# A feed-forward stage in pairs of batches, and one-hots made in the recurrent stage

## The chip, the cores and the metric

The kernel runs on one core of a Trainium2 chip. The time is that of one execution on the device, in microseconds (us). The kernel before took 943.0 us, the median of three runs (941.91 to 944.06). The kernel has four phases that follow each other behind barriers over all engines; this change touches the end of the first, the whole second and the start of the third.

## The reference, cut to what matters

The input x has 4 batches (B) of 256 tokens (S) and 256 channels (D). Four layers are added to it one after the other:

```python
x = x + l0_ffn(top_k_mask(side * cond * softmax(x)))      # the mask holds zeros and ones
x = x + l1_ffn(causal_conv(x, taps=cond, bias=b))         # four taps
x = x + l2_soft_moe(gru(cond, x))                         # 256 steps, state 4 x 256
x = x + l3_sparse_moe(attend_and_normalise(x))

def l0_ffn(x): return gelu(x @ W0.T + bias0) @ W1.T + bias1          # 256 -> 1024 -> 256, float16 results
def l1_ffn(x): return bitlinear(gelu_tanh(bitlinear(x, w1)), w2)     # 256 -> 1024 -> 256
def bitlinear(x, w):
    scale = 127 / clip(max(abs(x), axis=-1), 1e-5)        # one per token
    xq = clip(round(x * scale), -128, 127) / scale
    return xq @ ternary(w).T                              # weights round to -1, 0, 1 times a step
# l3: weighted = deltas * sigmoid(importance) for 8 experts and 2048 positions mask_idx
#     rows, cols = mask_idx // 256, mask_idx % 256: each value is added at (row, col) of a 256 x 256 matrix
```

## The kernel before

The first phase (`phase_topk`) makes the mask `k.picked` and prepares weights: W0 and W1 become a float16 high and a float16 low part (`low_part` on VectorE), `k.gated` holds the sparse values of the last layer, `k.bscale` the inverse steps of the ternary weights. The row and column number of each sparse position are computed from `idx` there.

The second phase (`phase_ffns`) does the first two layers batch by batch, 256 tokens each, channels on the partitions. Every engine has its own program, and semaphores order them. Helpers of TensorE: `widen` (L621 on, product L635: 8 groups of 4 products into banks 0 and 1, gelu by ScalarE at L744), `narrow` (L647), `to_tokens` (L660: transposes of x1 and of the convolution), `up` (L674 transposes quantised tokens, L684 widens them), `down` (L699, L705), `to_channels` (L714). VectorE adds the residual (L801, L804), convolves (L810, L814), quantises (L818 to L846) and adds the result (L854); ScalarE carries everything from PSUM to SBUF (L749, L755, L763, L768) and does the second gelu (L771). Rounding adds MAGIC in float32 and a second VectorE operation takes it off again and makes bfloat16 (L833, L846), so transposes are of bfloat16. `passes` sets the order: the widening of batch b+1, the tokens of b, `down(b-1)` with the narrowing of b+1 between its halves, `up(b)`; batches 1 and 2 run in a loop. GpSimd makes 32 one-hots of 128 x 256 meanwhile (L788), 16 of columns and 16 of rows, and copies results to `k.x2_tok` (L793).

The third phase (`phase_gru`) has 256 steps. In each, TensorE multiplies the state (L1050), ScalarE and VectorE make the next one by scans (L1188, L1191, L1192) and a subtraction, L1195, which gives the low float16 part of the state and increments `lo`; TensorE waits for it in the middle of a step. Two products of another kind are spread over the steps (L1095): one-hot of columns by `values`, which GpSimd makes from the one-hot of rows and the gated value (L963). Two values make a pair, used in two steps; pairs 0 to 15 are expert 0, one position chunk each. GpSimd's wait for `lo` (AHEAD = 6) keeps it a few values ahead and starts each just behind L1195.

## Time and profile before

| what | us |
|---|---|
| median of three timed runs | 943.0 |
| profiled execution | 943.25 |
| its span, first to last instruction | 941.3 |
| selection | 0 to 110.1 |
| feed-forward | 110.1 to 206.9 |
| recurrence | 206.9 to about 640 |

Over the span TensorE is busy 833.9 us (89%), VectorE 561.3, ScalarE 397.3, GpSimd 225.0. A busy time in the table of an engine counts overlapping instructions once; PE is TensorE, PEld its weight loads, DVE VectorE, ACT ScalarE, POOL GpSimd. A duration of a matmul row runs from its start to a modelled end, so a row of several holds the length of the pipeline once. "Idle before" names what ended the idle time of that engine.

### The profile page before, as it was taken

The page shows a single profiled execution, that of the slowest core. Times are in us where ns is not written, and L with a number is a line of the kernel's source. Part 1 is how long each engine was busy: PE and PEld are TensorE (multiplying, and loading weights), DVE is VectorE, ACT ScalarE, POOL GpSimd, SP SyncE. Part 2 cuts the span into 40 slices and gives each one's busy share as a digit, 9 for nine tenths or more (in the row PEclk, how much of TensorE's full clock was granted, in tenths as well). Part 3 has the DMA queues.
Part 4 walks back from the last instruction along what each step waited for, and adds up shares of the span by engine and source line. Part 5 has one row for each costly group of instructions (what it writes and reads, how often), then busy time and mean ns, then how long its engine had stood idle before and what let it go on. Part 6 is the DMA issues. An engine that isn't in the chain of part 4 may idle for free. (4 is left out here: it accounts for less than half of the span.)

```text
span 941.3 us, 32188 instructions
## 1 busy us (share of the span) xinstructions
PE 833.9 (89%) x13149; PEld 613.5 (65%) x13149; DVE 561.3 (60%) x2124; ACT 397.3 (42%) x1699; POOL 225.0 (24%) x413
## 2 busy tenths in 40 slices
PE   3678778639999999999999999985699998988998
PEld 2566556428787778878788788863266575665754
DVE  6999887645565544444444444447565657565587
ACT  3777556343333333333333333334436354544321
POOL 3000393003222366623222232236200000000100
PEclk9999799675555555555555555555799999999999
DMA  8500000000000000000000000003000000000000
GB/s 259 214 0 1 1 0 1 1 12 3 3 3 3 4 3 3 3 4 3 3 3 3 3 3 3 4 2 129 1 1 1 2 1 1 1 2 1 2 23 23
DMA packets 10584, 17.26 MB, mean 18 GB/s; under 512 B 2984, under 2 KB 8344, under 8 KB 10008
## 3 DMA queue, kind: packets, MB, share of 16 engines
q1 hardware_dynamic: 10456, 15.44, 5.0%
q8 instruction: 94, 1.54, 0.7%
q14 instruction: 34, 0.28, 0.1%
HBM read 14.39 MB, written 1.05 MB: 16 GB/s over the span
## 5 line engine op out<-in xcount | busy, mean ns | idle before, releaser
L1050 PEld LDWEIGHTS psum<-parts,w_hh_parts 128*128 128x128 f16 x8192 | 240.3, 104 | 89.0 <-DVE parts L1191 88.8
L1050 PE MATMUL psum<-parts,w_hh_parts 128*128 128x4 f16 (+1 forms) x8192 | 260.3, 168 | 3.5 <-DVE parts L1191 3.1
L963 POOL TENSOR_SCALAR values<-hot,gated_parts 128x256 f16<-128x256 f16 x256 | 122.3, 478 | 272.3 <-DVE parts L1195 248.8
L1095 PE MATMUL psum<-values,hot 128*128 128x256 f16 x512 | 169.7, 435 | 0.0
L1120 ACT ACTIVATE r_gate<-psum 128x8 f32<-128x8 f32 x256 | 46.3, 181 | 238.9 <-PE psum L1050 238.9
L1188 DVE TENSOR_TENSOR_SCAN n_in<-r_gate,psum 128x24 f32<-128x24 f32 x256 | 52.0, 203 | 134.4 <-ACT r_gate L1120 134.3
L1191 DVE TENSOR_TENSOR_SCAN parts<-k_gate,steps 128x24 f16<-128x24 f32 x256 | 53.2, 208 | 82.4 <-ACT steps L1127 82.4
L1020 PE MATMUL psum<-x_parts,w_ih_parts 128*128 128x64 f16 x576 | 90.1, 321 | 0.0
L1095 PEld LDWEIGHTS psum<-values,hot 128*128 128x128 f16 x512 | 75.5, 181 | 0.0
L1412 POOL TENSOR_TENSOR x_chan<-mu_lo,x_chan 128x256 f16<-128x256 f32 x8 | 5.1, 668 | 251.4 <-ACT x_chan L1811 251.4
L365 PE MATMUL psum<-hit,ones_bf 128*128 128x64 bf16 x1024 | 48.7, 198 | 18.2 <-DVE hit L495 18.2
L1125 ACT ACTIVATE k_gate<-psum 128x8 f32<-128x8 f32 x256 | 46.1, 180 | 37.5 <-PE psum L1050 0.2
L365 PEld LDWEIGHTS psum<-hit,ones_bf 128*128 128x128 bf16 x1024 | 37.9, 101 | 28.9 <-DVE hit L495 24.0
L1475 PE MATMUL psum<-hot,tok_w 128*128 128x512 f16 x192 | 46.0, 391 | 11.8 <-DVE tok_w L1926 6.9
L1127 ACT ACTIVATE steps<-n_in 128x8 f32<-128x8 f32 x256 | 53.0, 207 | 0.5 <-DVE n_in L1188 0.5
L1123 ACT ACTIVATE steps<-steps 128x8 f32<-128x8 f32 x255 | 52.8, 207 | 0.0
L1195 DVE TENSOR_TENSOR parts<-steps,parts 128x8 f16<-128x8 f32 x255 | 45.0, 177 | 8.9
L1438 PE MATMUL psum<-mu_hi,x_chan 128*128 128x512 f16 x128 | 44.6, 399 | 4.9 <-DVE x_chan L1892 2.7
L1611 PE MATMUL psum<-w_cat,x_chan 128*128 128x512 f16 (+1 forms) x240 | 48.0, 358 | 0.0
L1020 PEld LDWEIGHTS psum<-x_parts,w_ih_parts 128*128 128x128 f16 x576 | 46.6, 133 | 0.0
L1192 DVE TENSOR_TENSOR_SCAN steps<-k_gate,steps 128x24 f32<-128x24 f32 x256 | 46.4, 181 | 0.0
L1537 PE MATMUL psum<-slot_out,mu_unit 128*128 128x256 f16 x384 | 46.0, 280 | 0.0
(342 smaller groups left out, 1328.9 us busy)
## 6 DMA issues: line engine op xcount, KB each, us to landing
w<-in_w_dram SPq DMA_DIRECT2D x2, 1024.0 KB, 10.9
mu_unit<-in_mu_dram SPq DMA_DIRECT2D x1, 2048.0 KB, 14.7
bw<-in_bw_dram SPq DMA_DIRECT2D x2, 1024.0 KB, 18.1
moe_w<-in_moe_w_dram SPq DMA_DIRECT2D x2, 1024.0 KB, 6.1
x_tok<-in_x_dram SPq DMA_DIRECT2D x4, 256.0 KB, 4.8
x_chan<-in_x_chan_dram SPq DMA_DIRECT2D x1, 1024.0 KB, 8.7
out_dram<-junk SPq DMA_DIRECT2D x8, 128.0 KB, 1.7
w_ih<-in_w_ih_dram SPq DMA_DIRECT2D x1, 768.0 KB, 7.0
```

Source lines behind the costliest of these rows:

```text
L365: t = pe.matmul(bank[COUNT_BANK[b]][:, 0:TALLY], ones_bf[:, :], hit[:, b, n * TALLY:(n + 1) * TALLY], start=(n == 0), stop=(n == KC * S // ...
L963: pool.tensor_scalar(values[:, pair % RING, part, :], k.hot[:, 1, n, :], gated_parts[:, part, n, e:e + 1], 0.0, ALU.mult, ALU.add).then_in ...
L1020: pe.matmul(gate(q, m, c), w_ih[:, u, c, m * P:(m + 1) * P], x_parts[:, v, c, :].rearrange("p (b t) -> p b t", b=B)[:, :, blk * BLK:(blk + ...
L1050: return pe.matmul(out, w, state, start=False, stop=last, skip_group_check=True)
L1095: p = pe.matmul(bank[4 + c][:, 0:D], k.hot[:, 0, n, c * P:(c + 1) * P], values[:, pair % RING, part, :], start=(n == 0 and part == 0), sto ...
L1120: act.activation(r_gate[:, :, 2], bank[R_BANK[q]][:, j * GC:(j + 1) * GC], ACT.Sigmoid, scale=HSC ** -2).then_inc(s["r"], 1)
L1123: act.activation(steps[:, t, :, 1], steps[:, t, :, 2], ACT.Copy, scale=-1.0)
L1127: act.activation(steps[:, t, :, 0], n_in[:, :, 2], ACT.Tanh, scale=HSC ** -2).then_inc(s["n"], 1)
L1188: dve.tensor_tensor_scan(flat(n_in[:, :, :]), flat(r_gate[:, :, :]), bank[N_BANK[q]][:, 3 * j * GC:3 * (j + 1) * GC], 0.0, ALU.mult, ALU.a ...
L1191: dve.tensor_tensor_scan(flat(parts[:, :, :]), flat(k_gate[:, :, :]), flat(steps[:, t, :, :]), 0.0, ALU.mult, ALU.add).then_inc(s["hi"], 1)
L1192: dve.tensor_tensor_scan(flat(steps[:, t + 1, :, :]), flat(k_gate[:, :, :]), flat(steps[:, t, :, :]), 0.0, ALU.mult, ALU.add).then_inc(s[" ...
L1611: t = pe.matmul(bank[MAIN_BANK[n]][:, 0:w], y_parts[:, u, i, c, :], k.w_cat[:, v, c, n * 2 * D:n * 2 * D + w], start=(c == 0 and p == 0), ...
```

## The change

- The feed-forward stage works on two batches at a time (512 columns) where it can. Order of the first layer on TensorE: both widenings, then the narrowings. All loops are written out, no GpSimd work is left in the stage.
- MAGIC is taken off by ScalarE when it copies the transposes, so these are of float32 (hidden: 16 per batch in 4 groups instead of 16 in 2). The first tap of the convolution goes to ScalarE, and so does the last step of the ternary weights.
- `low_part(1)`, the clamp of `mu_inv` and the row, column and iota numbers move from the first phase to VectorE in the second.
- The one-hots are made by GpSimd inside the recurrence, two ahead of the first value of each of the first 16 pairs.

```diff
# phase_topk, VectorE: removed from its start and its end
-            c1.mark(dve.tensor_scalar(row_i[:, :], idx[:, :], 8, None, ALU.logical_shift_right))
-            c1.mark(dve.tensor_scalar(col_i[:, :], idx[:, :], D - 1, None, ALU.bitwise_and))
...
-            dve.tensor_copy(k.iota_f[:, :], iota_i[:, :]).then_inc(s_idx, 1)
...
-            c1.mark(dve.tensor_scalar(k.mu_inv[:, :], k.mu_inv[:, :], 1e-12 / MSC, None, ALU.max))
...
-            low_part(1, w1, k.w1_parts)
# phase_ffns, TensorE
+            def widen(hp, fs):
+                for f in fs:
+                    n = FC * hp + f
+                    if n >= 2:
+                        pe.wait_ge(s["gelu0"], n - 1)
+                    for c in range(KC):
+                        for part in range(2):
+                            t = pe.matmul(bank[f % 2][:, :], k.w0_parts[:, part, c, f * P:(f + 1) * P], k.picked[:, c, hp * NTOK:(hp + 1) * NTOK],
+                                          start=(c == 0 and part == 0), stop=(c == KC - 1 and part == 1))
+                    t.then_inc(s["l0_sum"], 1)
+
+            def narrow(hp, c):
+                pe.wait_ge(s["setup"], 1)
+                pe.wait_ge(s["gelu0"], FC * hp + FC)
+                if hp:
+                    pe.wait_ge(s["e16"], c + 1)
...
+            def to_tokens(b):
+                if b >= 2:
+                    pe.wait_ge(s["hact"], 8)
+                    pe.wait_ge(s["ch"], b - 1)
+                pe.wait_ge(s["x1"], KC * (b // HP) + KC)
...
+                pe.wait_ge(s["conv"], KC * (b // HP) + KC)
...
+            def up(b):
+                pe.wait_ge(s["rnd"], 2 * b + 2)
...
+                pe.wait_ge(s["q1"], b + 1)
+                for j in range(2):
+                    for half in range(2):
+                        n = 4 * b + 2 * j + half
+                        if n >= 2:
+                            pe.wait_ge(s["hact"], n - 1)
+                        for c in range(KC):
+                            t = pe.matmul(bank[6 + half][:, :], q_chan[:, b % 2, KC * j + c, :], k.q1[:, c, half * 512:(half + 1) * 512], start=(c == 0), stop=(c == KC - 1))
+                        t.then_inc(s["h"], 1)
+
+            def down(b):
+                for j in range(2):
+                    pe.wait_ge(s["rnd1"], 2 * b + j + 1)
+                    for half in range(2):
+                        n = 4 * b + 2 * j + half
+                        if n >= 2:
+                            pe.wait_ge(s["q2"], n - 1)
...
+                        for f in range(4):
+                            t = pe.transpose(bank[half][:, f * P:(f + 1) * P], hid1[:, b % 2, j, (4 * half + f) * P:(4 * half + f + 1) * P], k.ident[:, :])
+                        t.then_inc(s["t3"], 1)
+                pe.wait_ge(s["tern16"], 2)
+                for j in range(2):
+                    pe.wait_ge(s["q2"], 4 * b + 2 * j + 2)
+                    for f in range(FC):
+                        t = pe.matmul(bank[4 + b % 2][:, j * D:(j + 1) * D], hq_chan[:, b % 2, j, f, :], k.q2[:, f, :], start=(f == 0), stop=(f == FC - 1))
+                t.then_inc(s["o"], 1)
...
+            widen(0, range(FC))
+            widen(1, range(FC))
+            narrow(0, 0)
+            narrow(0, 1)
+            narrow(1, 0)
+            to_tokens(0)
+            to_tokens(1)
+            narrow(1, 1)
+            up(0)
+            up(1)
+            down(0)
+            down(1)
+            to_channels(0)
+            to_channels(1)
+            to_tokens(2)
+            to_tokens(3)
+            up(2)
+            up(3)
+            down(2)
+            to_channels(2)
+            down(3)
+            to_channels(3)
# ScalarE
+            gelus(0)
+            gelus(1)
+            ternary_out(0, k.q1)
+            ternary_out(1, k.q2)
+            act.wait_ge(s["setup"], 2)
+            first_tap(0)
+            tokens_out(0)
+            tokens_out(1)
+            first_tap(1)
+            hidden(0)
+            hidden(1)
+            hidden_out(0)
+            hidden_out(1)
+            channels_out(0)
+            channels_out(1)
+            tokens_out(2)
+            tokens_out(3)
+            hidden(2)
+            hidden(3)
+            hidden_out(2)
+            channels_out(2)
+            hidden_out(3)
+            channels_out(3)
# VectorE, after low_part(1), the ternary weights and the row, column and iota numbers
+            residual(0)
+            dve.wait_ge(s["setup"], 2)
+            convolve(0)
+            quantise_in(0)
+            quantise_in(1)
+            residual(1)
+            convolve(1)
+            quantise_hidden(0)
+            quantise_hidden(1)
+            result(0)
+            result(1)
+            quantise_in(2)
+            quantise_in(3)
+            ch.mark(dve.tensor_scalar(k.mu_inv[:, :], k.mu_inv[:, :], 1e-12 / MSC, None, ALU.max))
+            quantise_hidden(2)
+            quantise_hidden(3)
+            result(2)
+            result(3)
# phase_gru, GpSimd, in value(i)
+                if e == 0 and part == 0:
+                    for a, at in ((1, k.row_f), (0, k.col_f)):
+                        pool.tensor_scalar(k.hot[:, a, n, :], k.iota_f[:, :], at[:, n:n + 1], None, ALU.is_equal).then_inc(s["hot"], 1)
+                    pool.wait_ge(s["hot"], 2 * n + 1)
# phase_gru, TensorE, ahead of the product of a pair
+                if e == 0:
+                    pe.wait_ge(s["hot"], 2 * n + 2)
```

The helpers in words: `hidden(b)` copies `q_chan` and does four gelus of 512 columns (banks 6 and 7 in turn), `hidden_out(b)` four copies of 512 columns (banks 0 and 1 in turn), `first_tap` one scaled copy per channel chunk, `tokens_out` and `channels_out` one copy each, all on ScalarE. `residual`, `convolve`, `quantise_in`, `quantise_hidden` and `result` are the VectorE helpers of before, `residual` and `convolve` for 512 columns.

## Rows read from the trace of the kernel before

**Rows 1.** windows by stage: PE, PEld, DVE, ACT, POOL busy, granted clock, DMA share, GB/s:
```profile
110.10:206.90 96.80, 69.61 (x480) 48.80 (x480) 66.83 (x139) 48.36 (x82) 40.82 (x40) 0.80 0.00 1
```

**Rows 2.** groups of 110 to 207 us: busy and mean, idle before and who ended it:
```profile
L749 ACT ACTIVATE hq_chan<-psum 128x1024 bf16<-128x1024 bf16 x8 | 8.2, 1023 | 16.4 <-PE psum L699 16.4
...
L771 ACT ACTIVATE hid<-psum,dequant 128x512 f32<-128x512 f32 x16 | 10.1, 683 | 7.1 <-PE psum L684 7.1
...
L771 ACT ACT_TABLE_LOAD x3 | 3.8, 1283 | 0.1
...
L763 ACT ACTIVATE x_tok<-psum 128x512 f32<-128x512 f32 (+1 forms) x4 | 2.4, 598 | 0.5 <-PE psum L660 0.4
...
L839 DVE TENSOR_REDUCE amax<-hid 128x1 f32<-128x1024 f32 x8 | 9.5, 1211 | 5.0 <-ACT hid L771 5.0
...
L843 DVE TENSOR_SCALAR rnd<-hid,qmul 128x1024 f32<-128x1024 f32 x8 | 6.0, 788 | 0.1
```

**Rows 3.** windows inside the feed-forward stage, columns as in Rows 1:
```profile
108.10:114.80 6.70, 4.63 (x22) 2.85 (x23) 5.33 (x6) 3.17 (x5) 4.62 (x2) 0.50 0.02 4
...
114.90:138.70 23.80, 18.06 (x144) 12.95 (x142) 21.14 (x42) 12.96 (x24) 23.80 (x22) 1.00 0.00 0
...
173.00:189.90 16.90, 11.55 (x53) 7.20 (x52) 10.34 (x25) 4.95 (x8) 0.80 (x2) 0.50 0.00 1
```

**Rows 4.** timeline, start: start, duration, instruction, idle before and its releaser:
```profile
9.93 1.23 DVE L452 SCALAR_TENSOR_TENSOR x_tok<-x_tok,row_scale,outer 128x256 f32<-128x256 f32 x2 [2.00 <-POOL outer L281]
```

**Rows 5.** timeline, end of the selection and first feed-forward product:
```profile
105.82 0.29 DVE L570 TENSOR_TENSOR gated<-psum,imp 128x128 f32<-128x128 f32 x1 [0.29 <-PE psum L381]
...
106.77 2.27 DVE L552 SCALAR_TENSOR_TENSOR w_parts<-w,w_parts 128x2048 f16<-128x2048 f32 x1
...
110.17 1.23 PE L635 MATMUL psum<-picked,w_parts 128*128 128x256 f16 x5 [4.07 <-PEq L86]
```

**Rows 6.** timeline, TensorE groups at 2.4 GHz (149.95) and at 1.2 GHz:
```profile
149.95 1.04 PE L684 MATMUL psum<-q,q_chan 128*128 128x512 bf16 x4 [0.48 <-ACT q_chan L768]
...
177.27 1.06 PE L660 MATMUL psum<-ident,conv 128*128 128x128 f32 x4
...
181.81 1.89 PE L705 MATMUL psum<-q,hq_chan 128*128 128x256 bf16 x8 [1.12 <-ACT hq_chan L749]
...
188.24 1.87 PE L684 MATMUL psum<-q,q_chan 128*128 128x512 bf16 x4 [0.48 <-ACT q_chan L768]
```

**Rows 7.** timeline, quantising a batch and convolving the next, VectorE:
```profile
143.26 0.69 DVE L827 TENSOR_REDUCE amax<-psum 128x2 f32<-128x512 f32 x1 [1.18 <-PE psum L660]
...
145.09 0.88 DVE L830 TENSOR_SCALAR rnd<-psum,qmul 128x256 f32<-128x256 f32 x2
...
152.01 2.46 DVE L814 SCALAR_TENSOR_TENSOR conv<-x_chan,cond_chan,conv 128x256 f32<-128x256 f32 x6
```

**Rows 8.** instructions of L788 and L804, ns min/median/max; timeline of first values:
```profile
L788 POOL TENSOR_SCALAR hot<-iota_f,row_f x16: 915/930/2212, 131.2 to 146.9; 128x256 f16<-128x256 f32 x16
...
L804 DVE TENSOR_TENSOR x_chan<-e,x_chan x8: 406/414/418, 121.2 to 170.8; 128x256 f32<-128x256 f16 x8
...
215.38 2.75 POOL L963 TENSOR_SCALAR values<-hot,gated_parts 128x256 f16<-128x256 f16 x6 [8.03 <-DVE gated_parts L1164]
...
218.57 0.38 PE L1095 MATMUL psum<-values,hot 128*128 128x256 f16 x2
```

**Rows 9.** timeline, one step of the recurrence with a GpSimd cast across it:
```profile
627.82 1.01 PE L1050 MATMUL psum<-parts,w_hh_parts 128*128 128x4 f16 x32 [0.17 <-DVE parts L1191]
...
629.29 0.64 POOL L987 CAST w_cat<-w_base 128x512 f16<-128x512 f32 x1
...
629.44 1.27 PE L1050 MATMUL psum<-parts,w_hh_parts 128*128 128x4 f16 x32 [0.17 <-DVE parts L1191]
...
629.52 0.45 DVE L1195 TENSOR_TENSOR parts<-steps,parts 128x8 f16<-128x8 f32 x1
...
631.41 0.18 DVE L1195 TENSOR_TENSOR parts<-steps,parts 128x8 f16<-128x8 f32 x1
```

More of the change, by code:

```diff
@@ L607, in phase_ffns @@
+        amax = sb("amax", [P, 2, B, 2])
+        qmul = sb("qmul", [P, 2, B, 2])
+        dequant = sb("dequant", [P, 2, B, 2])
+        rnd = sb("rnd", [P, 2, 2, D])
+        q_chan = sb("q_chan", [P, 2, 2 * KC, P], BF16)
+        hid1 = sb("hid1", [P, 2, 2, FF])
+        hq_chan = sb("hq_chan", [P, 2, 2, FC, P], BF16)
         s = {n: k.sem("ff_" + n) for n in
-             "l0a gelu0 l0b e16 x1 tern conv cv t1 x1tok q1 t2 q1t h hact q2 t3 q2t o x2 t4 x2t hot quant1 quant2 pad rnd x2copy".split()}
+             "l0_sum gelu0 setup e16 x1 tap cv conv t1x t1c x1tok rnd t2 q1 h hact rnd1 t3 q2 o x2 t4 ch tern tern16 chain".split()}
@@ new lines, in first_tap, with tokens_out @@
+            def first_tap(hp):
+                for c in range(KC):
+                    act.wait_ge(s["x1"], KC * hp + c + 1)
+                    act.activation(pair(conv, c, hp), pair(x1_chan, c, hp)[:, :, 0:S], ACT.Identity, bias=k.conv_b[:, c:c + 1], scale=k.cond_chan[:, c, 0:1]).then_inc(s["tap"], 1)
+            def tokens_out(b):
+                act.wait_ge(s["t1x"], b + 1)
+                act.activation(k.x2_tok[:, 2 * b:2 * b + 2, :], bank[6 + b % 2][:, :].rearrange("p (j d) -> p j d", j=2), ACT.Copy).then_inc(s["x1tok"], 1)
@@ L776, in _ @@
[L776 to L793 removed]
+                act.wait_ge(s["t4"], b + 1)
@@ L932, in phase_gru @@
         s = {n: k.sem("gru_" + n) for n in
-             "init w_hi w_lo up x_hi x_lo bias load wcat gated r_sum n_sum z_sum r n n_in hi state lo val pair half sparse_hi sparse_out base inv unit mu_hi mu_lo".split()}
+             "hot init w_hi w_lo up x_hi x_lo bias load wcat gated r_sum n_sum z_sum r n n_in hi state lo val pair half sparse_hi sparse_out base inv unit mu_hi mu_lo".split()}
         block = ctx.enter_context(nc.Block())
```

352 lines of the change are left out of this document (116 added, 236 removed).

## The prediction

> **What bounds the kernel now.** I read the stages first, then the chain inside the one that is rebuilt. The windows by stage [rows 1] cut out the feed-forward stage, 110.1 to 206.9 us, between selection and recurrence. In it TensorE is busy 69.6 of 96.8 us, VectorE 66.8, ScalarE 48.4: no engine is full, so hand-overs and the order set its end. The groups there [rows 2] show it: ScalarE's copy of transposes (L749) waited 16.4 us for TensorE. The windows inside the stage [rows 3] give the granted clock, which has two levels, 1.2 GHz (0.50) and 2.4 GHz (1.00): 0.50 until 114.8, 1.00 while widening and narrowing lie among the rest, 0.50 from 173.0 to 189.9, when only quantised products are left. In the recurrence the chain from one state to the next is what counts, 1.62 us a step (627.82 to 629.44 [rows 9]).
>
> **The change, part by part.**
>
> *Selection, start.* Five small VectorE operations (row, column and iota) leave. VectorE stood idle 2.00 us behind them until GpSimd's `outer` was in [rows 4], so they hide behind it: 0.
>
> *Selection, end* [rows 5]. `low_part(1)`, 2.27 us, is the last work of the phase and the first product of the next phase came 1.13 us after its end (109.04 to 110.17). It moves into the next phase, whose VectorE has nothing due for 20 us. The clamp of `mu_inv` (1.23 us) also moves, but `gated` waited for TensorE at 105.82 anyway: 0. The phase ends where `low_part(1)` began, at 106.77, or some 0.1 later: **-2.2 us**. Bounds: 0, if the barrier waits for something else, to -2.3.
>
> *Feed-forward.* I lay the new order out by hand from 0 = first product. Durations: four 512-column products span 1.04 us at 2.4 GHz, 1.87 at 1.2; four fp32 transposes 1.06 at 1.2 [rows 6]. The span holds one pipeline length of about 0.17 and then doubles with the clock's half, so one product of 512 columns costs 0.22 or 0.43 and the four transposes span 0.60 at 2.4. ScalarE: gelu over 512 0.68, copy over 512 0.60, table load 1.28; VectorE: reduction over 1024 1.21, `rnd` over 1024 0.79 with its tail, 0.71 apart [rows 2]. Quantising a batch of tokens, from the reduction (143.26) to the last `rnd` (145.09 + 0.88), took 2.7 [rows 7]. No row has a convolution step over 512; six over 256 took 2.46 beside an idle GpSimd [rows 7], 0.41 each, and 2048 of that operation 2.27 [rows 5], so 0.68. `e16` from PSUM: the reduction of 512 took 0.69 [rows 7], I take 0.75, and for the residual add 0.68. Hand-overs are 0.05 each.
> - *Widening.* Two groups alternate over two banks, so a pair costs 1.04 + 0.68 + 0.09 = 1.81 us; at 1.2 GHz TensorE alone is 2 x 1.71 = 3.42. All sixteen groups: 14.5, plus 0.3 for the table load and 1.8 because the clock starts low (it was 0.50 for the first 4.6 us [rows 3]; the new stage starts denser): 16.6.
> - *Narrowing*: 16 x 0.216 = 3.5 each, three in a row: 20.1, 23.5, 27.0. `hid0` for both pairs exists, nothing is waited for. After the second sum (23.7) come `e16` 0.75, residual 0.68, first tap on ScalarE 0.60 and six steps of 0.68: convolution ready at 29.4, its transposes at 30.05, with 1.9 us of TensorE idle. Fourth narrowing until 34.6.
> - *VectorE* quantises batches 0 and 1 (2.65 each) to 35.4, adds the second residual to 38.3, convolves to 42.4. ScalarE has `first_tap(1)` ahead of `hidden(0)`: queued behind it are the copy of `q_chan` and eight gelus, and TensorE waits for these from 35.1. So `q_chan` is out at 39.55, and with the table load the first gelu starts at 40.85. This wait is new.
> - *Up 0 and 1* (from here two numbers, the clock at 2.4 and at 1.2 GHz): two banks again, per pair of gelus 0.60 or 1.02 (two products) + 0.68 + 0.09 = 1.37 or 1.79, near TensorE's own 1.71: four gelus of batch 0 end at 43.6 or 44.1; transposes 0.60, `q_chan` 0.60, first products 0.60, four gelus more: 47.6 or 49.2. *Quantise hidden*, each 2 x 1.21 + 0.75 (its small operations) + 1.42 = 4.6, the first starts with gelu 2, the second's last reduction after gelu 8: ends 51.6 or 52.6. *Down 0, 1*: eight hand-overs of transposes and copies, 0.65 each ((0.60 + 0.60 + 0.09)/2) or some 0.87 at 1.2 GHz, and eight products of 256 behind them (1.89 at 1.2 [rows 6], 1.04 at 2.4). Batch 0: copies until 50.2 or 52.8, output 51.2 or 54.6. Batch 1 can only follow in TensorE's queue: copies 54.2 or 58.7, output 55.2 or 60.5, result 0.96 more: 56.2 or 61.5.
> - *Tokens 2 and 3* only follow `to_channels(1)` and `channels_out`, four groups of transposes; then the same chain again: conversions 57.9 or 64.1, quantised to 63.2 or 69.4, gelus end 69.2 or 77.2, hidden quantised 73.6 or 80.6. Result 2 is behind `quantise_hidden(3)` on VectorE, and `to_channels(2)` stands in TensorE's queue ahead of `down(3)`: 75.1 or 84.2. Then transposes of `down(3)`, its four copies (3.2 or 4.1), products, result 0.96, transposes, copy 0.60: 81.6 or 92.9.
> The stage was 110.17 to 206.86, 96.7 us. Between 81.6 (clock up after the start) and 92.9 (1.2 GHz from 35 on) I take 90.0, because the nearest row, the stretch with quantised products alone, had 0.50 throughout [rows 3]: **-6.7 us**. Bounds: -15.1 and -3.8.
>
> *Recurrence.* The 32 one-hots leave a stage where GpSimd was hidden and join the first 32 steps. One takes 0.93 us (median of the second sixteen), six values 2.75 [rows 8]: 2 x 0.93 + 2 x 0.47 = 2.8 us a pair of steps, against 2 x 1.62. GpSimd starts at 215.38, so pair 0 is ready at 218.2; TensorE took it at 218.57 [rows 8]. No product waits. But the values stood just behind VectorE's `parts` subtraction (L1195), and GpSimd will now run over it. Where GpSimd did that once, at 629.52, L1195 took 0.45 instead of 0.18 (as at 631.41), until just behind the end of GpSimd's cast (629.93), and from one L1195 to the next passed 1.89 us for 1.62 [rows 9]: the whole 0.27 came from L1195, none from the scans. How long a one-hot would hold L1195 no row shows. From below: the nearest is the residual add, also of two inputs, which took 406 to 418 ns in all eight cases, the first ones (from 121.2) while one-hots ran on without a break to 147 [rows 8]: 0. From above: held for the rest of whichever GpSimd operation runs. GpSimd starts six values ahead and runs without a break until the wait for `lo` holds it; it gains 1.2 us a pair once steps are 2.0 long, so some ten steps pass that way, each with (1.86/2.8) x 0.47 + (0.94/2.8) x 0.24 = 0.39 us of waiting; then some eight pairs start right behind an L1195, so that the next one, 1.46 us on, falls into the second one-hot (0.93 to 1.87) and waits 0.4: 3.9 + 3.3 = 7.2. I take **+1.0**, near the residual add. The Trainium skill (SBUF — State Buffer, Who interferes with whom) states that a VectorE operation with two inputs in SBUF and a GpSimd operation that reads SBUF exclude each other, the later one blocked until the other has ended. By that rule the trace agrees at 629.52 and not in the residual adds, and the recurrence would pay the upper bound.
>
> *Sum*, on the profiled execution: 943.25 (span 941.3) - 2.2 - 6.7 + 1.0 = 935.4. The median of the three timed runs is 943.0, 0.25 lower, which I neglect: I predict **935.4 us**, its own range 929 to 940.
>
> **Rivals.**
> - *A, GpSimd takes back the gain.* Every `parts` subtraction of the first steps waits out the one-hot: 943.25 - 2.2 - 6.7 + 7.2 = 941.6, no change. For it: 629.52 [rows 9]. Against: the residual adds. 11%.
> - *B, the clock stays up.* Bursts are longer with pairs (eight 512-column products in a row per batch), so 2.4 GHz is kept after 35: stage 81.6, total 943.25 - 2.2 - 15.1 + 1.0 = 926.9. For it: 1.00 where work was mixed [rows 3]. Against: 0.50 from 173.0 to 189.9, where TensorE was busy 11.55 of 16.9 us. 20%.
> - *C, slower: the clock stays at 1.2 GHz through widening and narrowing.* Sixteen groups then cost 27.4 (+10.8), four narrowings 6.83 each; the second residual starts at 55.5 instead of 35.4. Stage 110, total 943.25 - 2.2 + 13.4 + 1.0 = 955.5. It decides once this part loses 7.9 us, that is some 16 of its 35 us at 1.2. For it: the first 4.6 us were low. Against: the same work, less dense, had 1.00 from 114.9 to 138.7. 9%.
> The change does what it says by its waits; I see no rival there.
>
> **How the numbers follow.** Forecast 60%, A 11, B 20, C 9. A measurement of this kernel can tell about 0.2%, 1.9 us. Forecast and B are faster, a sliver of the forecast's upper tail and A are the same: faster 0.80, same 0.11, slower 0.09. The range 926 to 943 takes in A and most of B.
>
> **What would show it.** First feed-forward product near 108.0; sixteen groups in 16 to 17 us; the first `q_chan` copy about 39.5 us after the start, behind the second first tap; stage length 88 to 93 with the clock at 0.50 in most of its second half (B: near 1.00, 82); steps 1 to 32 of the recurrence at 1.62 to 1.70 with L1195 mostly 0.18 (A: half of them over 0.3). Wrong would be a stage over 96, or TensorE waiting for `values` or `hot`.

## The result and the profile after

The kernel after took 929.74 us, the median of four runs (929.41 to 930.31), beside 943.21 us for the kernel before on the same chip: a ratio of 0.986, with a 95% interval of 0.984 to 0.988. So it is 13.5 us faster, where 7.9 were forecast. The span went from 941.3 to 928.6 us, by 12.7. Cutting both traces at the same instructions gives where these lie:

| stretch | before | after | moved | forecast |
|---|---|---|---|---|
| start to VectorE's product with `outer` | 9.93 | 10.42 | +0.5 | 0 |
| from there to the stage's first weight load | 100.2 | 98.1 | -2.1 | -2.2 |
| feed-forward stage, to the end of its last copy | 96.7 | 82.1 | -14.6 | -6.7 |
| from there to the first scan of `parts` | 12.1 | 12.1 | 0.0 | 0 |
| first 32 steps, scan to scan | 52.6 | 56.8 | +4.2 | +1.0 |
| steps 33 to 255 | 366.0 | 366.3 | +0.3 | 0 |
| from the last scan to the end | 303.7 | 302.8 | -1.0 | 0 |

Three things are left to explain: a stage that is 8 us shorter than forecast, a recurrence that pays four times what was forecast, and small shifts outside the change.

The windows of the kernel after, cut at its first product, its last gelu of the first layer, the end of the fourth narrowing and the two ends of the slow stretch, answer to [rows 1, 3]. The columns are the busy time of PE, PEld, DVE, ACT and POOL, the granted clock (1.00 is 2.4 GHz, 0.50 is 1.2), DMA share and GB/s.

```profile
108.53:125.10 16.57, 16.12 (x65) 5.58 (x66) 7.76 (x11) 11.48 (x16) 0.00 (x0) 0.90 0.00 1
125.10:142.80 17.70, 15.73 (x82) 8.12 (x81) 10.95 (x24) 7.10 (x7) 0.00 (x0) 1.00 0.00 0
142.80:156.60 13.80, 8.76 (x27) 3.06 (x25) 12.55 (x20) 8.80 (x12) 0.00 (x0) 0.63 0.01 1
156.60:190.70 34.10, 24.69 (x184) 18.10 (x182) 21.03 (x47) 18.67 (x33) 0.00 (x0) 1.00 0.00 0
```

The first layer keeps TensorE busy for 31.9 of 34.3 us. Then comes the one slow stretch, 10.2 us from 146.4 to 156.6, and after it the clock stands at 1.00 for all 34 us of quantised products. [Rows 3] had 0.50 for 16.9 us of such work in the kernel before. That is the difference on which the forecast and its rival B parted.

The slow stretch begins beside a hole on TensorE. The timeline of the kernel after around it: start, duration, instruction, idle before it and who ended that.

```profile
142.65 0.60 PE L647 MATMUL psum<-ident,rnd 128*128 128x128 f32 x4
...
147.35 3.80 PE L658 MATMUL psum<-q,q_chan 128*128 128x512 bf16 x8 [4.10 <-ACT q_chan L736]
150.94 1.06 PE L647 MATMUL psum<-ident,rnd 128*128 128x128 f32 x4
...
144.53 0.81 ACT L726 ACTIVATE conv<-x_chan,conv_b,cond_chan 128x512 f32<-128x512 f32 x1 [4.96 <-DVE x_chan L792]
145.91 0.81 ACT L726 ACTIVATE conv<-x_chan,conv_b,cond_chan 128x512 f32<-128x512 f32 x1 [0.57 <-DVE x_chan L792]
146.63 0.57 ACT L736 ACTIVATE q_chan<-psum 128x512 bf16<-128x512 f32 x1
147.23 1.28 ACT L742 ACT_TABLE_LOAD   x1
148.52 1.42 ACT L742 ACTIVATE hid<-psum,dequant 128x512 f32<-128x512 f32 x2
```

TensorE has finished the transposes of the quantised tokens and waits 4.1 us for `q_chan`. ScalarE was idle for most of that time, but its copy is queued behind the two first taps of the second pair, which wait for VectorE's residual. This is the wait that the prediction called new; the copy ends 38.7 us after the first load, where it said 39.55. At 150.94 four fp32 transposes take 1.06 us, as at 1.2 GHz in [rows 6].

The end of the selection and the first product, same view, answer to [rows 5]:

```profile
107.17 0.17 DVE L568 RECIPROCAL bscale<-step_q 128x2 f32<-128x2 f32 x1
...
108.56 2.29 DVE L845 SCALAR_TENSOR_TENSOR w_parts<-w,w_parts 128x2048 f16<-128x2048 f32 x1 [1.22 <-PEq L86]
108.56 1.16 PE L611 MATMUL psum<-picked,w_parts 128*128 128x512 f16 x3 [1.97 <-PEq L86]
```

The low part of W1 (L845) now runs beside the first products, and the phase ends with the small reciprocal.

In the recurrence the one-hots and the scans meet. Two steps of the kernel after:

```profile
226.13 0.92 POOL L956 TENSOR_SCALAR hot<-iota_f,row_f 128x256 f16<-128x256 f32 x1 [0.73 <-DVE parts L1192]
226.62 0.20 DVE L1185 TENSOR_TENSOR_SCAN n_in<-r_gate,psum 128x24 f32<-128x24 f32 x1 [0.33 <-ACT r_gate L1117]
...
227.03 0.92 POOL L956 TENSOR_SCALAR hot<-iota_f,col_f 128x256 f16<-128x256 f32 x1
227.15 0.41 DVE L1188 TENSOR_TENSOR_SCAN parts<-k_gate,steps 128x24 f16<-128x24 f32 x1 [0.32 <-ACT steps L1124]
227.48 0.17 DVE L1189 TENSOR_TENSOR_SCAN steps<-k_gate,steps 128x24 f32<-128x24 f32 x1
227.61 0.93 PEld L1045 LDWEIGHTS psum<-parts,w_hh_parts 128*128 128x128 f16 x32 [0.53 <-DVE parts L1188]
...
228.98 0.21 DVE L1188 TENSOR_TENSOR_SCAN parts<-k_gate,steps 128x24 f16<-128x24 f32 x1 [0.32 <-ACT steps L1124]
```

The row one-hot starts just behind the subtraction and is harmless: the next scan (L1185) comes 0.49 us later and takes its 0.20. That scan has one input in PSUM, and it was never held, also where it began 0.18 us behind a one-hot (208.34 behind 208.16). All 256 of it took 202 to 204 ns:

```profile
L1185 DVE TENSOR_TENSOR_SCAN n_in<-r_gate,psum x256: 202/203/204, 202.3 to 625.3; 128x24 f32<-128x24 f32 x128
```

The column one-hot starts 0.12 us ahead of the scan of `parts` (L1188), which takes 0.41 us instead of 0.21, and TensorE waits 0.2 us longer for the state. From the ninth step to the 26th every second step is 1.83 us instead of 1.63; in the first eight, where GpSimd runs its six values and their one-hots without a break, steps are 1.78 to 2.35 us. Beside e10, which makes no one-hots there, the first eight steps lose 2.9 us in all and the steps from the ninth to the 26th 1.6. The last one-hot is made in step 26, and the loss ends there.

### The profile page after: what moved, and what is told of

Same layout as the page of the kernel before. It is cut to its first block and busy times, and to the rows that moved or that the text cites. A ratio compares the mean times of both kernels' runs of the same rounds, so it can differ in the third digit from the quotient of the medians.

```text
span 928.6 us, 31739 instructions
## 1 busy us (share of the span) xinstructions
PE 832.5 (90%) x13021; PEld 600.0 (65%) x13021; DVE 547.6 (59%) x2078; ACT 395.0 (43%) x1685; POOL 212.5 (23%) x405
## 5 line engine op out<-in xcount | busy, mean ns | idle before, releaser
L1185 DVE TENSOR_TENSOR_SCAN n_in<-r_gate,psum 128x24 f32<-128x24 f32 x256 | 52.0, 203 | 134.0 <-ACT r_gate L1117 133.9
L1188 DVE TENSOR_TENSOR_SCAN parts<-k_gate,steps 128x24 f16<-128x24 f32 x256 | 56.3, 220 | 82.7 <-ACT steps L1124 82.7
L366 PE MATMUL psum<-hit,ones_bf 128*128 128x64 bf16 x1024 | 48.8, 199 | 18.0 <-DVE hit L488 18.0
L1189 DVE TENSOR_TENSOR_SCAN steps<-k_gate,steps 128x24 f32<-128x24 f32 x256 | 47.4, 185 | 0.0
```

The costliest lines, as they stand in the source:

```text
L366: t = pe.matmul(bank[COUNT_BANK[b]][:, 0:TALLY], ones_bf[:, :], hit[:, b, n * TALLY:(n + 1) * TALLY], start=(n == 0), stop=(n == KC * S // ...
L1188: dve.tensor_tensor_scan(flat(parts[:, :, :]), flat(k_gate[:, :, :]), flat(steps[:, t, :, :]), 0.0, ALU.mult, ALU.add).then_inc(s["hi"], 1)
```

## The experiments

Each run was timed beside the kernel before on its chip; ratios are to that. "Stage" runs from the first weight load of the feed-forward stage to the end of its last copy, "32 steps" from the first scan of `parts` to the 33rd, both from the one profiled execution. Executions of one kernel differ by several microseconds (the kernel after in its second timing: 923.5 to 932.2), so causes are read from the stretches, one execution each, and only the versions from the medians.

| run | median (range) | ratio [interval] | stage | 32 steps |
|---|---|---|---|---|
| after | 929.74 (929.41-930.31) | 0.986 [0.984, 0.988] | 82.1 | 56.8 |
| e1 one-hots by GpSimd in the stage | 926.73 (925.98-930.7) | 0.985 [0.982, 0.988] | 82.9 | 52.2 |
| e2 one-hots by VectorE in the stage | 923.91 (922.07-926.14) | 0.981 [0.978, 0.983] | 81.2 | 52.3 |
| e3 a one-hot a step | 931.42 (930.52-931.99) | 0.989 [0.987, 0.991] | 82.2 | 56.8 |
| e4 before, one-hots in the recurrence | 944.33 (942.61-946.04) | 1.003 [1.001, 1.004] | 94.1 | 55.7 |
| e5 order pair by pair | 932.29 (931.81-933.18) | 0.991 [0.989, 0.993] | 85.5 | 57.0 |
| e6 taps behind gelus | 931.05 (927.08-931.9) | 0.990 [0.988, 0.992] | 83.4 | 56.4 |
| e7 hole filled | 928.47 (925.56-928.9) | 0.986 [0.983, 0.988] | 81.0 | 56.4 |
| e8 low part back | 932.54 (932.48-935.13) | 0.992 [0.990, 0.995] | 82.5 | 56.7 |
| e9 after again | 930.2 (923.5-932.2) | 0.985 [0.983, 0.988] | 82.1 | 56.8 |
| e10 as e2 again | 925.97 (923.83-927.79) | 0.982 [0.980, 0.984] | 81.2 | 52.3 |
| e11 e2 and the fill | 923.82 (922.36-926.64) | 0.980 [0.978, 0.982] | 82.0 | 52.5 |
| e12 e2 and fills in four places | 924.03 (917.95-924.99) | 0.978 [0.976, 0.981] | 80.0 | 52.2 |

### Where the recurrence loses its time

**e1**, the one-hots back to GpSimd in the feed-forward stage:

```diff
# feed-forward stage: the five idx/iota operations first on VectorE, and
+        def _(pool):
+            pool.wait_ge(s["chain"], 5)
+            for n in range(NSC):
+                for a, at in ((1, k.row_f), (0, k.col_f)):
+                    pool.tensor_scalar(k.hot[:, a, n, :], k.iota_f[:, :], at[:, n:n + 1], None, ALU.is_equal)...
# recurrence
-                if e == 0 and part == 0:
-                    for a, at in ((1, k.row_f), (0, k.col_f)):
-                        pool.tensor_scalar(k.hot[:, a, n, :], ...)
```

> The kernel after, with its 32 one-hots made by GpSimd in the feed-forward stage again (the row, column and iota numbers first on VectorE there), none in the recurrence. Theory H (in the recurrence the column one-hot, begun 0.13 us ahead of the scan of the parts, holds that scan: 0.41 us instead of 0.21, so a pair of steps takes 3.46 instead of 3.26, and the start-up of the first eight steps loses 2 us more): the first 32 steps fall back from 56.8 to about 52.6 us, -4.2. In the feed-forward stage 32 x 0.92 = 29.5 us of GpSimd then lie from about 110 to 140, beside the residual and convolution of VectorE: 0 to +3 there. Sum 925.5 to 928.7. Rival P (the recurrent stage is late for another reason, such as TensorE's new wait for the one-hots or the granted clock): the steps keep most of the 4.2 and the time is 929.7 or more.

The 32 steps fell from 56.8 to 52.2 us, shorter even than the 52.6 of the kernel before. Theory H holds, rival P falls. The stage, 82.9 us, pays 0.8, and 1.7 beside the 81.2 of e2. The timeline of e1, VectorE and GpSimd in the stage, shows what GpSimd does there:

```profile
109.90 2.28 DVE L858 SCALAR_TENSOR_TENSOR w_parts<-w,w_parts 128x2048 f16<-128x2048 f32 x1
...
130.19 0.91 DVE L799 TENSOR_TENSOR x_chan<-e,x_chan 128x512 f32<-128x512 f16 x1
...
134.14 5.45 DVE L810 SCALAR_TENSOR_TENSOR conv<-x_chan,cond_chan,conv 128x512 f32<-128x512 f32 x6
...
110.09 3.77 POOL L787 TENSOR_SCALAR hot<-iota_f,row_f 128x256 f16<-128x256 f32 x1 [95.79 <-DVE col_f L857]
...
112.14 1.47 DVE L848 TENSOR_SCALAR bw<-bw,bscale 128x2048 f32<-128x2048 f32 x1
...
113.84 2.75 POOL L787 TENSOR_SCALAR hot<-iota_f,col_f 128x256 f16<-128x256 f32 x1
...
141.80 0.42 DVE L818 TENSOR_SCALAR qmul<-qmul 128x2 f32<-128x2 f32 x1
```

It goes both ways. The first one-hot, begun 0.19 us behind VectorE's two-input operation L858, took 3.77 us instead of 0.92. Not all of that is L858's, which ended at 112.18, 1.7 us before the one-hot. From there on VectorE ran `tensor_scalar` operations with one large SBUF input (L848, L850), and the next two one-hots, which met only these, took 2.75 and 1.88 us. Small ones are held too: L818, a `tensor_scalar` of 128x2 that begins 0.53 us into a one-hot, took 0.42 us instead of 0.17 and ended 0.03 us behind the one-hot's end. So operations with one SBUF input can meet GpSimd as well. Later, one residual add took 0.91 us where the kernel after had 0.69, and the six convolution steps took 5.45 us from the first to the last; in the kernel after they took 4.36, a wait of 0.22 included.

**e4**, the kernel before with its one-hots in the recurrence, else unchanged:

> The kernel before with only one edit of the change: its one-hots are made in the recurrence, by GpSimd, as in the kernel after. Theory H: the first 32 steps take 56.8 instead of 52.6 us, +4.2, and the feed-forward stage, rid of 29.5 us of GpSimd, gains 0 to 2 us: 945.4 to 947.4. The prediction on record (+1.0, scans not stretched): 942 to 944.2. Rival P (the loss comes only with the new stage ahead of it, its clock or its buffers): 943.2 or less.

The 32 steps took 55.7 us, 3.1 more, and the run is slower than before, 1.003 [1.001, 1.004]. So the loss needs nothing of the new stage. The stage, without GpSimd's one-hots, took 94.1 us instead of 96.7; in the groups of VectorE's instructions its 24 convolution steps fell from 529 to 478 ns. So some of those 2.6 us, which the forecast did not list, came with the move of the one-hots; the clock fell at other places too, so that not all of it need be theirs (the mean granted clock of the stage was 0.84, before 0.80).

**e3**, each one-hot behind its own low part:

```diff
                     for a, at in ((1, k.row_f), (0, k.col_f)):
+                        if a == 0 and i >= AHEAD:
+                            pool.wait_ge(s["lo"], i - AHEAD + 3)
                         pool.tensor_scalar(k.hot[:, a, n, :], ...)
```

> The kernel after, but in the recurrence the column one-hot of a pair waits for the low part of the next step, so each of the two one-hots of a pair starts right behind a low part, 0.5 us ahead of the next scan and 1.0 us ahead of the scan of the parts; the two values follow the column one-hot and now straddle the scan of the parts. Theory H with values that hold nothing: the pair of steps falls to 3.26 us, 32 steps to 52.6 to 54, time 925.5 to 927. Theory H with values that hold as one-hots do: the values take the column one-hot's place ahead of the scan, nothing is won, 929.7. Rival P: 929.7 too, but then no scan is longer than 0.21 us.

Nothing was won: 56.8 us for the 32 steps. The column one-hot no longer touches the scan, but the values behind it do. From the timeline of e3:

```profile
225.15 0.42 DVE L1190 TENSOR_TENSOR_SCAN parts<-k_gate,steps 128x24 f16<-128x24 f32 x1 [0.33 <-ACT steps L1126]
...
225.70 0.31 DVE L1194 TENSOR_TENSOR parts<-steps,parts 128x8 f16<-128x8 f32 x1
...
224.13 0.93 POOL L958 TENSOR_SCALAR hot<-iota_f,col_f 128x256 f16<-128x256 f32 x1 [0.70 <-DVE parts L1194]
225.03 0.96 POOL L960 TENSOR_SCALAR values<-hot,gated_parts 128x256 f16<-128x256 f16 x2
```

The first value holds the scan (0.42), the second the subtraction (0.31 instead of 0.17). In a pair of steps the two values cost 0.34 us together, where the column one-hot cost 0.20. The equal totals are chance: in e3 the first nine steps lose 1.7 us against e10 and the later ones 2.8, in the kernel after 2.9 and 1.6. This is the second branch of what was expected: values hold as one-hots do. In this chain, what hurts is not the one-hot as such but a GpSimd operation started a moment before a short VectorE operation on two SBUF inputs. Three GpSimd pieces of 0.92 us cannot all start behind the subtractions of two steps.

**e2**, the one-hots on VectorE itself, where it is idle:

```diff
+            ch.wait()
+            for n in range(NSC):
+                for a, at in ((1, k.row_f), (0, k.col_f)):
+                    ch.mark(dve.tensor_scalar(k.hot[:, a, n, :], k.iota_f[:, :], at[:, n:n + 1], None, ALU.is_equal))
             dve.wait_ge(k.load_small, 64)
```

> The kernel after, with its 32 one-hots made by VectorE in the feed-forward stage, where it is idle from 116.4 to 128.7 us; none in the recurrence, none on GpSimd. One costs 0.3 us if it goes like the cast of 128x256 (0.29) and 0.48 if like the rounding of 128x256 out of PSUM: 32 x 0.3 = 9.6 us fit into the 12.2 us of idle time, 32 x 0.48 = 15.4 us would delay the first e16 by 3 us. Theory H: recurrence -4.2, stage 0 to +3: 925.5 to 928.7, the first the likelier. Rival P: recurrence as in the kernel after, 929.7 or more.

First and last of the 32 one-hots and what follows them, from the timeline of e2:

```profile
117.02 0.35 DVE L859 TENSOR_SCALAR hot<-iota_f,row_f 128x256 f16<-128x256 f32 x1
...
125.17 0.34 DVE L859 TENSOR_SCALAR hot<-iota_f,col_f 128x256 f16<-128x256 f32 x1
129.99 0.75 DVE L790 TENSOR_SCALAR e<-psum,bias 128x512 f16<-128x512 f32 x1 [4.48 <-PE psum L622]
```

One starts 0.26 us behind the other: 8.5 us for all, where GpSimd needs 29.4, and VectorE still waits 4.48 us for TensorE afterwards. In the groups of the first steps the scan of `parts` is at its old length; first the kernel after, then the same kernel as e2 in its second timing:

```profile
L1188 DVE TENSOR_TENSOR_SCAN parts<-k_gate,steps 128x24 f16<-128x24 f32 x33 | 9.8, 298 | 10.6 <-ACT steps L1124 10.6
L1189 DVE TENSOR_TENSOR_SCAN steps<-k_gate,steps 128x24 f32<-128x24 f32 x33 | 6.9, 210 | 0.0
...
L1192 DVE TENSOR_TENSOR parts<-steps,parts 128x8 f16<-128x8 f32 x33 | 6.4, 193 | 1.1
```

```profile
L1186 DVE TENSOR_TENSOR_SCAN parts<-k_gate,steps 128x24 f16<-128x24 f32 x33 | 6.9, 208 | 10.5 <-ACT steps L1122 10.5
...
L1187 DVE TENSOR_TENSOR_SCAN steps<-k_gate,steps 128x24 f32<-128x24 f32 x33 | 6.0, 183 | 0.0
L1190 DVE TENSOR_TENSOR parts<-steps,parts 128x8 f16<-128x8 f32 x33 | 5.8, 175 | 1.1
```

The mean scan of `parts` falls from 298 to 208 ns, the state's scan from 210 to 183, the subtraction from 193 to 175.

### What the clock costs in the stage

**e7**, the hole filled with products whose results nobody reads:

```diff
                 t.then_inc(s["t2"], 1)
+                if b == 0:
+                    for _ in range(19):
+                        pe.matmul(bank[1][:, :], k.w0_parts[:, 0, 0, 0:P], k.picked[:, 0, 0:NTOK], start=True, stop=True)
```

> The kernel after, with 19 products of 128x512 (into a bank that nobody reads, their results are left out of everything) on TensorE between the first transposes of the quantised tokens and the wait for q_chan, where it stands idle for 4.1 us: 19 x 0.216 = 4.1 us at 2.4 GHz, 8.2 at 1.2. Theory K: the granted clock stays at 1.0 through the stage from 112 on, the stretch of 0.5 from 146.4 to 156.6 is gone, and the eight widening products of each of batches 0 and 1, now 3.80 and 3.68 us, are bound by gelus alone: -0.5 to -1.5, 928.2 to 929.2. Rival W: the stretch of 0.5 comes all the same and nothing is won, 929.7; where it comes inside the fill, +2 to +4 (931.7 to 933.7).

The granted clock stayed at 1.00 from 111.5 to 169.5 us and the stage took 81.0 us, 1.1 less. That is one profile, and where the clock falls varies. So the fill was run again on top of e2, beside a second timing of the kernel after and of e2.

> The kernel after, unchanged, so that the versions sent with it are compared on the same chip and hour: 929.7 within 1.5 us.

> The kernel of the run with the one-hots on VectorE in the feed-forward stage, unchanged, beside the kernel after. Theory H: 4.5 us less than the kernel after of the same call (recurrence -4.5, stage within 1 us), 925.2 where that stands at 929.7.

> The one-hots on VectorE and the 19 filling products in TensorE's hole behind the first transposes of the quantised tokens. Theory K: the granted clock stays at 1.0 through that hole and the stage falls by about 1 us against the run without the fill (82.1 to 81.0 was seen with the fill alone), 924.2 where the kernel after stands at 929.7. Rival W (the one profile with the fill kept its clock by chance; in six profiles the fall came at different places): no difference, 925.2.

> As the run before it, with 7 more such products ahead of the first transposes of batch 2 (TensorE idle for 1.57 us there) and 4 behind those of batches 2 and 3 (0.89 and 1.03 us). Theory K: the short fall at 169.5 to 172.5 of the run with the first fill goes too; it held 2 us of work on the path, at most -0.5: 923.7 to 924.2. Rival F (the filling products stand ahead of work that is ready sooner than they end): +0.3 to +1.

The windows of e12, from the end of the fourth narrowing on:

```profile
143.00:156.60 13.60, 10.63 (x56) 5.17 (x56) 13.17 (x21) 9.91 (x15) 0.00 (x0) 1.00 0.00 0
156.60:188.80 32.20, 26.21 (x187) 18.15 (x186) 20.07 (x46) 17.00 (x30) 0.00 (x0) 1.00 0.00 1
```

and its timeline at the place of the hole:

```profile
143.31 4.26 PE L651 MATMUL psum<-picked,w_parts 128*128 128x512 f16 x19
147.79 0.81 PE L661 MATMUL psum<-q,q_chan 128*128 128x512 bf16 x3 [0.22 <-issue]
...
152.76 2.65 ACT L747 ACTIVATE hid<-psum,dequant 128x512 f32<-128x512 f32 x4 [0.89 <-PE psum L661]
```

In e12 the clock is 1.00 from 113 us to the end of the stage, and the stage takes 80.0 us. Its eighth gelu of the second layer ends 46.7 us after the first load, in the kernel after 48.8 us: the slow stretch of 10.2 us cost 2.0, and nearly all that the stage gained is there. In all nine profiles of the new stage without the fill the clock fell somewhere between 139 and 159 us, for 10.2 us in four of them (after, e3, e8, e9), for some 3 us once or twice in the other five; in the three with the fill it stayed at 1.00 from the fill on until 169.5 us or longer. In e11 it fell for 3 us at 139.5, ahead of the fill, and again at 170, and the stage took 82.0. So theory K is borne out for this hole and rival W is not. But the fill does not rule every fall, and why the same hole brought 10.2 us of slow clock in some profiles and 3 in others (e1, e2, e10) stays open.

In medians the fills are worth little: e10, e11 and e12 stand at 925.97, 923.82 and 924.03, with ranges that overlap. Against the kernel after timed beside them (930.2) e10 has 4.2 us less and e12 6.2. **The medians of e2, e11 and e12 (923.9, 923.8, 924.0) cannot be told apart; e12 has the shortest stage, and e2 does without dummy work.**

### Order and queues

**e5**, the order by pairs:

```diff
             widen(0, range(FC))
-            widen(1, range(FC))
             narrow(0, 0)
             narrow(0, 1)
+            widen(1, range(FC))
```

> The kernel after, but TensorE's order in the first layer is widening, narrowing of the first pair, then widening, narrowing of the second (both counts of the waits adjusted, nothing else moved). In the kernel after the first pair's last gelu is hidden behind the second widening; here TensorE waits for it (0.27 + 0.69 us, about 1.0), and ScalarE stands idle through the two narrowings of 3.4 us, so that its second eight gelus, the two conversions of ternary weights (3.70) and the first taps come 7.9 us later, while the second pair's narrowing starts 1 us later. Theory O: the first tap starts at 136.9 instead of 130.2, the convolution of the first pair is ready at about 142.5 instead of 137.8, and the stage ends 4 to 5 us later: 933.5 to 935. Rival O2 (VectorE has the first pair's residual early, and this makes up for it): 929.7 within 1 us. Rival O3 (the holes on TensorE take the granted clock down earlier): over 936.

The stage took 85.5 us, 3.4 more, a little under the 4 to 5 of theory O. The timeline of e5:

```profile
117.67 7.07 PE L622 MATMUL psum<-hid,w_parts 128*128 128x512 f16 x32 [0.87 <-ACT hid L717]
...
125.64 0.69 ACT L717 ACTIVATE hid<-psum,bias 128x512 f16<-128x512 f32 x1 [8.11 <-PE psum L611]
...
136.14 1.51 ACT L726 ACTIVATE conv<-x_chan,conv_b,cond_chan 128x512 f32<-128x512 f32 x2
...
141.17 0.66 PE L639 MATMUL psum<-ident,conv 128*128 128x128 f32 x4 [4.38 <-DVE conv L803]
```

TensorE waits 0.87 us for the eighth gelu, ScalarE then stands idle for 8.1 us through the two narrowings, and the first taps come only behind eight more gelus and the two conversions. So the convolution's transposes start 33.7 us after the first load instead of 29.3. "Both widenings, then both narrowings" is worth about these 3.4 us (the clock was low for twice some 3 us here and for 10.2 in the kernel after, which the difference includes) because the second widening covers the last gelus of the first, and ScalarE's queue runs through.

**e6**, the first taps of the second pair behind the gelus of batch 0:

```diff
-            first_tap(1)
             hidden(0)
+            first_tap(1)
             hidden(1)
# VectorE
             residual(1)
-            convolve(1)
             quantise_hidden(0)
+            convolve(1)
```

> The kernel after, but on ScalarE the copy of q_chan and the four gelus of batch 0 go ahead of the first taps of the second pair, and on VectorE the quantising of hidden batch 0 goes ahead of the convolution of the second pair. Theory Q (TensorE's wait of 4.1 us, from 143.3 to 147.35, is the queue of ScalarE: the copy stands behind two taps that wait for the residual): the copy runs at about 143.3 instead of 146.63, the first gelu at 145.2 instead of 148.52, and the hole shrinks to 1 us. Of the 3.3 us VectorE takes back what it has then in a row, the end of the convolution about 156: I take -1.5 in all, 928.2, between -3.3 and +1 (926.4 to 930.7). For the clock: theory K (the granted clock falls at 146.4 because TensorE stood in that hole) expects no stretch of 0.5 near there; rival W (it falls whatever TensorE does there) expects it as before.

The stage took 83.4 us, 1.3 more, where -3.3 to +1 were given; theory Q falls. From the timeline of e6:

```profile
145.69 0.60 ACT L736 ACTIVATE q_chan<-psum 128x512 bf16<-128x512 f32 x1 [4.93 <-PE psum L647]
...
147.60 2.65 ACT L742 ACTIVATE hid<-psum,dequant 128x512 f32<-128x512 f32 x4
...
153.60 4.06 DVE L803 SCALAR_TENSOR_TENSOR conv<-x_chan,cond_chan,conv 128x512 f32<-128x512 f32 x6
```

The hole on TensorE did shrink to 1.0 us. But the clock fell at 139.5 here, in the middle of the fourth narrowing, which then took 4.44 us instead of 3.62, so the first gelu starts 38.6 us after the first load, only 1.4 earlier. And the convolution now lies in front of `quantise_hidden(1)`, which ends 53.1 us after the first load instead of 52.2. A wait was moved from TensorE to VectorE. On the clock the run decides nothing: no 10 us stretch, but a short fall at 139.5 and another at 153.

**e8**, the low part of W1 back at the end of the selection:

> The kernel after, with only the low part of W1 (2.27 us on VectorE) moved back from the start of the feed-forward stage to the end of the selection. On record is 2.2 us for it. Theory S (it stood alone on the path, the stage's barrier waits for it, and in the stage it is hidden): +2.2, 931.9; the stage's first product comes 2.3 us later after VectorE's last operation of the selection than in the kernel after. Rival S2 (half of it hides behind what the barrier does anyway): +1.1. The start of the selection varies by its first loads (the product with outer started at 9.38 to 10.59 us in six profiles), so the distance between that product and the stage's first one is to be read, 98.1 us in the kernel after.

From the product with `outer` to the first weight load passed 100.1 us instead of 98.1: +2.0, theory S. The stage kept its length (82.5).

```profile
107.06 2.27 DVE L545 SCALAR_TENSOR_TENSOR w_parts<-w,w_parts 128x2048 f16<-128x2048 f32 x1
110.46 1.01 PE L612 MATMUL psum<-picked,w_parts 128*128 128x512 f16 x2 [4.07 <-PEq L86]
```

These two lines are of its timeline: nothing runs beside the low part, and the first product follows 1.13 us behind it, as in [rows 5].

## Why the prediction was right or wrong

- *Selection, start (0).* Right for the change. The product with `outer` came 0.5 us later, but in the two profiles with the old front it starts at 9.93 and 10.31 us, in the twelve with the new one at 9.38 to 10.93. With one and the same front it moves by more than this shift, so no effect of the edit is shown.
- *Selection, end (-2.2).* Right: -2.1, and 2.0 when undone (e8). Whole stretches do not show it so sharply: from `outer` to the first load the eleven profiles without the low part took 97.9 to 99.7 us. The end of the stretch does: from the reciprocal's end to the first load pass 3.3 us in the three profiles with the low part (before, e4, e8) and 1.2 in all eleven without.
- *Feed-forward (-6.7, came out at -14.6).* The chain laid out by hand held at nearly every milestone (us from the first load or product):

| milestone | forecast (2.4 / 1.2 GHz) | after |
|---|---|---|
| sixteen groups of the first layer | 16.6 | 16.5 |
| convolution ready | 29.4 | 29.2 |
| first gelu of the second layer | 40.85 | 40.0 |
| eighth gelu ends | 47.6 / 49.2 | 48.8 |
| batches 2 and 3 quantised | 63.2 / 69.4 | 63.6 |
| gelus end | 69.2 / 77.2 | 70.4 |
| hidden quantised | 73.6 / 80.6 | 74.1 |
| end | 81.6 / 92.9 | 82.1 |

  The step that failed is the last one, the choice of 90.0 between 81.6 and 92.9 "because the nearest row, the stretch with quantised products alone, had 0.50 throughout". The price was right: 92.9 assumes 1.2 GHz for 57.9 us and asks 11.3 us for it, 0.20 us for each, and the 10.2 us that were slow cost 2.0 (after against e12), 0.20 for each again. What was wrong is how much of the stage would be slow. Rival B, priced at 926.9 and given 20%, is what happened to the clock. Its ground, that pairs make longer bursts, is only consistent with the windows: TensorE is busy 24.7 of 34.1 us in the second half of the stage (72%), against 11.55 of 16.9 (68%) in the stretch that was at 0.50 in [rows 3]. Nor was that stretch a steady row: in e4, where TensorE's program in this stage is the one of before, the clock was low for 10.2 us of that stretch, not for all 16.9.

  What raised the clock in the second half was not isolated; the runs show only what a hole does at one place. What they add is that it is no accident of one profile: in all twelve profiles of the new stage the clock was low for at most 3.5 us between 159 us and the stage's last copy. The price of 0.20 is a mean for mixed work: in e11 two falls of some 3 us, the first over the fourth narrowing, left the stage 2.0 us behind e12. And of the parts of the rebuild only the order was taken apart (e5, e6); what batches in pairs, MAGIC on ScalarE and the first tap there each gave was not measured, and e4 says that up to 2.6 us came with GpSimd's departure. Single durations were off both ways and cancelled: the first tap took 0.81 us, not 0.60, and the copies of transposes came 0.70 us apart, not 0.65; with the clock up all through (e12) the stage was 1.6 us shorter than its forecast of 81.6.
- *Recurrence (+1.0, came out at +4.2).* The bounds, 0 to 7.2, held, and the value taken between them was wrong. Two steps of it failed. "The whole 0.27 came from L1195, none from the scans" was read from one step, in which no scan fell into the cast; in fact the scans pay most of it. By the group rows above, 33 instances each, the kernel after against e10: the scan of `parts` 298 against 208 ns, the state's scan 210 against 183, the subtraction 193 against 175. That is 135 ns a step, 4.5 us, which is the whole difference between their 32 steps (56.8 and 52.3), and it holds step by step: in every one of the 32 but the 20th, where 0.12 us of holding cost 0.04, the step is longer by what these three were held, within 0.04 us. And the residual add was the wrong neighbour. The trace of the kernel before had a better one in the same stage, the instructions of L814, a VectorE operation on two inputs in SBUF, beside GpSimd's one-hots:

```profile
L814 DVE SCALAR_TENSOR_TENSOR conv<-x_chan,cond_chan,conv x24: 470/476/694, 122.7 to 173.8; 128x256 f32<-128x256 f32 x24
```

  Its longest took 694 ns, its shortest 470. Eight residual adds between 406 and 418 ns [rows 8] showed only that none of the eight fell badly. The one at 130.71 began 0.42 us into a one-hot, that at 121.51 followed a residual add which had begun before the one-hot did, and there it was the one-hot that took longer, 1.39 us. In e1 one fell badly and took 0.91 us. The new `hot` waits cost nothing, as forecast: the products that wait for them have no idle time before them in the kernel after,

```profile
L1092 PE MATMUL psum<-values,hot 128*128 128x256 f16 x512 | 169.8, 435 | 0.0
```

  and the held operations account for all.

  The Trainium skill (SBUF — State Buffer, Who interferes with whom) states that a VectorE operation with two inputs in SBUF and a GpSimd operation that reads SBUF exclude each other until the first has ended. By that rule the scans had to be held, and the traces agree that they are, and that GpSimd waits where VectorE was first (e1's one-hot of 3.77 us began under L858). For how long, the measurement decides: behind the values of e3 the scan ended at 225.57 and the subtraction at 226.01, each as its value ended (225.5 and 225.99), as the rule says; but the scan of the kernel after begun at 227.15 ended at 227.56, 0.53 us after the start of a one-hot that lasted 0.92. The scans at 202.77 (L1188) and 212.68 (L1189), begun 0.01 us behind one-hots, ended 0.53 to 0.54 us after the one-hots' start as well. Rival A, which priced every meeting up to GpSimd's end, had the course right, a run without breaks and then one meeting in each pair, though the operation met in a pair is the scan and not the subtraction. It put 3.9 and 3.3 us on the two parts; they cost 2.9 and 1.6.
- *Outside the change.* The last 303 us came out 1.0 us shorter. No edit touches them. The code there is the same in all fourteen profiles: the stretch takes 302.3 to 303.8 us in thirteen and 298.5 in one (e6). What the clock does behind the recurrence differs between executions; the shift is within that spread.
- *The total.* 929.74 lies inside the range of 926 to 943 and just inside the forecast's own, 929 to 940, 5.7 us under its value. In the spans it is 4.8: -7.9 from the stage, +3.5 from the recurrence, -0.4 from all else. That it lies inside the forecast's own range is luck: two errors of opposite sign cancelled in part. The signs that were named for the forecast, a stage of 88 to 93 us with the clock at 0.50 in most of its second half and steps of 1.62 to 1.70, did not come; the stage is the one named for B. Had the recurrence cost its +1.0, that stage would have given 943.25 - 2.2 - 14.6 + 1.0 = 927.5, outside the forecast's own range.

## What to carry to other kernels

A choice between two clock levels is worth a row of its own: price the part at each level, and do not let one stretch that was slow in one profile decide between them. Put the value between the two prices, or say that it is a guess. When GpSimd work is moved beside a latency chain, look for every VectorE operation on two SBUF inputs in that chain, scans included (and, after e1, for `tensor_scalar` on one), and take the neighbour's price from the slowest instance of such an operation (the maximum), not from a group that happened to be missed. And before moving work to where it is hidden, look for idle time on the faster engine: VectorE made in 8.5 idle microseconds what GpSimd needs 29.4 for, and that gave back the recurrence's 4.5 us.

## What the runs showed of the hardware

- A GpSimd operation started 0.12 us ahead of a VectorE scan on two SBUF inputs stretched it from 0.21 us to 0.41 (a one-hot of 0.92 us from fp32) or 0.42 (a value of 0.48 us from f16): in both cases until some 0.5 us after GpSimd's start, which is the value's end but not the one-hot's. The scan with one input in PSUM took 202 to 204 ns in all 256 instances, one of them 0.18 us behind a one-hot's start.
- A `tensor_scalar` of 128x2 with one SBUF input, begun 0.53 us into a one-hot, took 0.42 us instead of 0.17, to the one-hot's end (e1).
- In the other direction a GpSimd one-hot of 0.92 us took 3.77 us when begun 0.19 us behind a VectorE operation of 2.28 us on two inputs in SBUF that a `tensor_scalar` of 1.47 us followed, and 2.75 and 1.88 us beside such `tensor_scalar` operations of 128x2048 alone (e1).
- TensorE's granted clock fell to 1.2 GHz beside a wait of 4.1 us that followed 34 us at over 90% busy, and stood at 2.4 GHz again 10.2 us later, in four profiles with the same hole (146.4 to 156.6 in the kernel after); in the other three with that hole (e1, e2, e10) it was low for some 3 us at a time. With 19 products in that wait it did not fall there in any of three profiles. The fall of 10.2 us cost 2.0.
